# Lane attention with stacked one-pass score products, and a row normalisation moved to GpSimd

**Profile.** One profiled execution on the slowest core, in us unless ns is written; L12 is line 12 of the kernel. 1 busy time (PEld: TensorE's weight loads), 2 busy tenths in 40 slices (PEclk: granted clock), 3 DMA queues, 4 the chain that ended last, 5 costly groups with the idle time before them and its releaser, 6 DMA issues. The chain is left out here.

```text
span 3398.2 us, 52110 instructions
## 1 busy us (share of the span) xinstructions
PE 3209.0 (94%) x20924; PEld 2468.5 (73%) x20924; DVE 1418.4 (42%) x2020; ACT 893.4 (26%) x1233; POOL 347.8 (10%) x304
## 2 busy tenths in 40 slices
PE   7999569998999989999999799999999999999999
PEld 4555437777788866666666688888888888778877
DVE  6888688872200027887786322122221212300000
ACT  3333344332211125555454211111111111200000
POOL 2000000000000012332332101011111010000000
PEclk9999779998999989999999899999999999999999
DMA  6776512212421241221221522222222223643443
GB/s 142 151 153 135 191 59 72 75 63 93 137 74 56 74 136 65 87 92 74 86 87 50 182 96 95 94 100 87 100 89 97 96 92 127 214 144 97 144 139 104
DMA packets 341895, 361.09 MB, mean 106 GB/s; under 512 B 154624, under 2 KB 261744, under 8 KB 339840
## 3 DMA queue, kind: packets, MB, share of 16 engines
q1 hardware_dynamic: 338304, 356.28, 33.3%
q10 hardware_dynamic: 3456, 2.90, 0.3%
HBM read 215.23 MB, written 135.36 MB: 103 GB/s over the span
## 5 line engine op out<-in xcount | busy, mean ns | idle before, releaser
L2338 PE MATMUL g_ps<-g_xs,g_wt 128*128 128x512 f32 x4128 | 950.4, 391 | 0.0
L2338 PEld LDWEIGHTS g_ps<-g_xs,g_wt 128*128 128x128 f32 x4128 | 775.8, 189 | 160.3
L2397 PE MATMUL g_ps<-g_wd,g_h 128*128 128x512 f32 x2016 | 464.2, 393 | 6.8 <-DVE g_act_out L2254 3.5
L2397 PEld LDWEIGHTS g_ps<-g_wd,g_h 128*128 128x128 f32 x2016 | 381.7, 190 | 88.9 <-DMA g_h<-g_hidden 4.3
L2254 DVE SCALAR_TENSOR_TENSOR g_act_out<-g_ps,g_g,g_act_out 128x512 f32<-128x512 f32 (+1 forms) x88 | 66.1, 751 | 672.8 <-ACT g_act_out L2187 672.7
L2187 ACT ACTIVATE g_act_out<-g_ps 128x512 f32<-128x512 f32 (+1 forms) x88 | 52.6, 598 | 634.4 <-PE g_ps L2338 634.4
L1345 PE MATMUL kv_gps<-kv_xh,kv_wh 128*128 128x512 f32 x512 | 202.1, 395 | 1.0 <-DVE kv_xl L1290 1.0
L1345 PE MATMUL kv_gps<-kv_xh,kv_wl 128*128 128x512 f32 x512 | 199.9, 390 | 0.0
L1345 PE MATMUL kv_gps<-kv_xl,kv_wh 128*128 128x512 f32 x512 | 199.6, 390 | 0.0
L1068 PE MATMUL f_gps<-f_xt,f_qwh 128*128 128x256 f32 x1024 | 192.1, 288 | 1.4 <-DVE f_xt L919 1.4
L2127 POOL TENSOR_TENSOR g_wt<-g_raw,g_wt 128x1024 fp32r<-128x1024 f32 x43 | 102.9, 2393 | 854.1 <-ACT g_wt L2164 854.1
(11 more groups left out here) (270 smaller groups left out, 4320.8 us busy)
## 6 DMA issues: line engine op xcount, KB each, us to landing
g_h<-g_hidden SPq DMA_DIRECT2D x176, 256.0 KB, 2.6
g_hidden<-g_h SPq DMA_DIRECT2D x84, 512.0 KB, 2.7
kv<-kv_y SPq DMA_DIRECT2D x16, 1024.0 KB, 5.6
g_down<-g_raw SPq DMA_DIRECT2D x22, 512.0 KB, 2.8
g_raw<-g_down SPq DMA_DIRECT2D x22, 512.0 KB, 4.1
g_raw<-in_L_ffn_gate_w_dram SPq DMA_DIRECT2D x21, 512.0 KB, 3.9
g_raw<-in_L_ffn_up_w_dram SPq DMA_DIRECT2D x21, 512.0 KB, 3.9
g_raw<-in_L_ffn_down_w_dram SPq DMA_DIRECT2D x21, 512.0 KB, 4.0
```

Of the source, the lines that this page charges most:

```text
L2338: w = pe.matmul(gps[:, c % 2, m, :], wt[m][i][:, l, ks], xs[c][:, r, k, :], start=(k == 0 and a == 0), stop=(k == NK - 1 and a == 2))
L2397: w = pe.matmul(to, tile[:, p % RING, l, cols], wd[f][:, r, os], start=(f == 0 and a == 0), stop=False)
```

**Timings so far.**

| | before |
|---|---|
| time, median of 3 | 3404.05 us (3400.84 to 3405.44) |
| span of the profiled execution | 3398.2 us |
| busy: PE, PEld | 94%, 73% of the span |
| busy: DVE, ACT, POOL | 42%, 26%, 10% |
| projections, 1100 to 1150 us: PE, DVE busy | 50.00, 2.45 us of 50 |
| lane attention, 1400 to 1500 us: PE, DVE busy | 99.66, 81.40 us of 100 |
| the same: ACT, POOL busy; PE clock | 56.67, 28.16 us of 100; 1.00 |

**Reference program.**

```python
def interfere(x):
    return x + 0.1 * amp[0] * jnp.einsum('bhsdi,hij->bhsdj', x, interference)
qh, kh, vh = (interfere(qh), interfere(kh), interfere(vh))   # projections of x (q) and of the context (k, v)
scores = jnp.einsum('bhqdm,bhkdm->bhqkm', qh, kh) / math.sqrt(dk)
weights = jax.nn.softmax(scores, axis=3)
out = jnp.einsum('bhqkm,bhkdm->bhqdm', weights, vh)
out = jnp.transpose(out, (0, 2, 1, 3, 4)).reshape(b, s, dm)
return out @ Wo.T + bo                                        # x = x + tanh(g) * this; then the next row normalisation
```

**Change tried.** Each head and lane gets a stack of 48 rows in memory: 16 channels as high, high and low halves of the queries, and as high, low and high halves of the keys, so that one fp32r product over 48 rows gives the sum of three. The projections split the keys (ScalarE the high half, VectorE the low one) and the queries of the previous stage (ScalarE, GpSimd) and store each half to the places that it has in the stacks; the lane attention loads the stacks, four tiles a batch, and masks nothing. A step has eight products of 128 columns in place of two of 512. The normalised rows are made by GpSimd.

```diff
+COPIES = ((0, 0, 1), (0, 1, 0))
 # projections, SP
+            def store_keys(n, h):
+                wait_apart(sp, S["c1"], (S["gl"], NC * n + 2 * h + 2))
+                for j, part in enumerate(COPIES[1]):
+                    for a in range(2):
+                        to = qk[B // 2 * h:B // 2 * h + B // 2].rearrange("b n w a j r t -> n w a j r b t")
+                        sp.dma_start(to[n, 1, a, j], y[64 * a:64 * a + 64, 2 * h + part, :].rearrange("p (b t) -> p b t", t=P)
+                                     ).then_inc(kst[h], 16)
...
+            def store_queries(b, i):
+                wait_apart(sp, S["c1"], (S["ql"], b + 1))
+                for j, part in enumerate(COPIES[0]):
+                    for a in range(2):
+                        to = qk.rearrange("b n w a j r t -> b w a j r n t")
+                        sp.dma_start(to[b, 0, a, j], qs[64 * a:64 * a + 64, part, :].bitcast(F32).rearrange("p (n t) -> p n t", t=P)
+                                     ).then_inc(S["qst"], 16)
+
+            def step(n, i, key, batches):
+                if not isinstance(n, int) or n + 2 < NB:
+                    wait_apart(sp, S["c1"], (S["wld"], 16 * n + 32), (S["wp"], n + 1))
+                    load_w(n + 2, i)
+                for b, at in batches[0:1]:
+                    load_queries(b, at)
+                if key:
+                    store_keys(n, 0)
+                for b, at in batches[0:1]:
+                    store_queries(b, at)
+                for b, at in batches[1:]:
+                    load_queries(b, at)
+                if key:
+                    store_keys(n, 1)
+                for b, at in batches[1:]:
+                    store_queries(b, at)
+                if not key:
+                    store_values(n, i)
 # projections, VectorE
+            def key_rest(n, c):
+                wait_apart(dve, S["c1"], (S["ge"], NC * n + c + 1))
+                cols = bass.ts(c % 2, 512)
+                dve.scalar_tensor_tensor(out=y[:, c // 2 * 2 + 1, cols].bitcast(F32R), in0=gps[:, c, :], scalar=bmix[:, bass.ts(n, 1)],
+                                         in1=y[:, c // 2 * 2, cols], op0=ALU.add, op1=ALU.subtract).then_inc(S["gl"], 1)
...
+def stacked_loads(sp, tile, qk, b, r, done):
+
+    for a in range(2):
+        src = qk.rearrange("b (r n) w a j (d m) t -> b r a (j d) (n w) (m t)", n=2, m=4)
+        sp.dma_start(tile[64 * a:64 * a + 48].rearrange("p n w t -> p (n w) t").bitcast(F32), src[b, r, a]).then_inc(done, 16)
 # lane attention, SP
+            for r in range(1, 4):
+                stacked_loads(sp, qk[r], qk_in, 0, r, qkl[r])
             load_wo(4)
             load_wo(5)
...
 # lane attention, GpSimd
-                for c in range(NK):
-                    i = NK * b + c
-                    if not (first and c < 2):
-                        pool.wait_ge(S["s"], i - 1)
-                    pool.tensor_tensor(km[:, c % 2, :, :], um[:, :].unsqueeze(2).to_broadcast([P, M, P]),
-                                       kv[par][:, c, :].unsqueeze(1).to_broadcast([P, M, P]), ALU.mult).then_inc(S["km"], 1)
-                    if c == 1 and not first:
-                        residual(b - 1)
+                if not first:
+                    residual(b - 1)
...
                 pool.tensor_tensor(rstd[:, :], mv[:, 1:2], half[:, :], ALU.pow).then_inc(S["rstd"], 1)
+                wait_apart(pool, S["c1"], (S["rstd"], n + 1), *([] if isinstance(n, int) and n == 0 else [(S["ynout"], 16 * n)]))
+                pool.tensor_scalar(yn[:, :], y[:, :], mv[:, 0:1], rstd[:, 0:1], ALU.subtract, ALU.mult).then_inc(S["yn"], 1)
 # lane attention, VectorE
-                dve.tensor_scalar(yn[:, :], y[:, :], mv[:, 0:1], rstd[:, 0:1], ALU.subtract, ALU.mult).then_inc(S["yn"], 1)
 # lane attention, TensorE
-                pe.wait_ge(S["km"], NK * b + c + 1)
-                if c == 0:
-                    pe.wait_ge(S["ql"], 16 * b + 16)
-                for a in range(2):
-
-                    rows = slice(64 * a, 64 * a + 64)
-                    m = pe.matmul(rflat[:, sl, 512 * a:512 * a + 512], q[par][rows, c, :],
-                                  km[rows, c % 2, :, :].rearrange("p m t -> p (m t)"), start=True, stop=True)
+                if c % 2 == 0:
+                    pe.wait_ge(qkl[c // 2], 32 * b + 32)
+                tile = qk[c // 2]
+                for h in range(M):
+                    for a in range(2):
+
+                        rows = slice(64 * a, 64 * a + 3 * HD)
+                        m = pe.matmul(ring[:, sl, M * a + h, :], tile[rows, c % 2, 0, P * h:P * h + P],
+                                      tile[rows, c % 2, 1, P * h:P * h + P], start=True, stop=True)
```

**After the run.** The edit cost 0.6% of the run time.

The changed kernel takes 3420.7 us (median, 3417.37 to 3424.86) against 3402.45 us of the kernel before on the same chip: a ratio of 1.006, 95% interval 1.0044 to 1.0076. It is slower by about 18 us.

| stretch of the span, us | before | after | difference |
|---|---|---|---|
| up to the projections | 827.4 | 830.3 | +2.9 |
| projections | 423.9 | 450.6 | +26.7 |
| lane attention | 632.7 | 623.8 | -8.9 |
| last stage, to the end | 1514.2 | 1511.5 | -2.7 |
| span | 3398.2 | 3416.2 | +18.0 |

The account below looks back on a forecast made before the run. VectorE, level with TensorE, was taken to bound lane attention: about 5 us gained, against 2 to 4 us at its start and about 1 us at its end, with stores fitting; 3402 us, no change, between 3386 and 3430.

Parts of the forecast that it names:

- the lane attention 5 us faster: Lane attention: a step gains 0.08 us at most, in about four steps a batch; about 0.3 us a batch, 5 us over sixteen.
- stores in the projections that just fit: Projections: 24 MB of keys and 24 MB of queries stored where 8 MB of keys went, expected to fit the queues.
- The step that failed: Projections: a key step carries 5.5 MB instead of 1.5, about 230 GB/s and 0.8 of the queues, expected to fit.
- The rival it named: Projections: key steps do not fit, 3 us over in each of eight, giving 3428 us; slower had chance 0.32.
- VectorE as the limit of the lane attention: Lane attention: VectorE needs 2.95 us a step, so TensorE's possible 2.3 to 2.8 us cannot be used.
- the estimate of 0.3 to 0.8: Lane attention score product: eight one-pass products of 128 columns take 0.3 to 0.8 us instead of 1.06 us.
- The floor of 2.95 us: Lane attention: VectorE's time from one row maximum to the next with scores waiting, 1399.63 to 1402.58, its four instructions unchanged.
- The normalisation on GpSimd: Lane attention: moving it frees VectorE only while it waits for the projection, worth nothing; the final one lengthens by about 1 us.
- The start of the lane attention: First batch of lane attention: 2.4 MB of stacked loads go ahead of the output weights, costing 2 to 4 us.

**Why the prediction was wrong.**

**The forecast.** It said no change, 3402 us: the lane attention 5 us faster, a start and an end of that stage that cost 3 to 5 us, and stores in the projections that just fit. The kernel became 18 us slower, 3420.7 against 3402.45 us.

**The main cause: a load in the wrong place of SP's order.** The projections grew by 26.7 us (423.9 to 450.6 us), of which TensorE stood 20.6 us in three waits for the next weight block and 0.5 us in a fourth wait. Another 3.5 us are the slower clock behind the two waits of over 8 us (granted 0.83 and 0.80 in their 25 us windows), where 16 products take 3.78 us in place of 2.05; the last 2 us are small pieces, not split further. SP issues all these transfers one behind the other, in the order of its program. The load of a weight block comes behind all stores of the step before (a step is the work on one weight block), and those of the queries wait for a load, a copy on ScalarE and a subtraction on GpSimd. Where two query batches fall into one step, 24 stores of about 1 us each stand ahead of the load; in the step after it SP stood 9.4 and 7.8 us for the split of a batch. With only the load moved, ahead of the query stores and the second half of the key stores, and the same bytes and number of transfers, the waits for weights were gone, the projections took 428.1 us and the kernel 3400.29 us, 20.4 us less. How much of each wait is the stores' own time and how much SP's standing was not tried apart.

**The step that failed: the queue judged by its average.** The prediction put the cost of the new stores in the projections at nothing: it set 5.5 MB a key step against 1.5 MB at 0.22 of the queues, got 0.8, and took that to fit. The sum itself was low, the share was 0.91 to 0.95. But the key steps did fit, save for one wait of 3.5 us early on (943 to 947 us): between 950 and 1075 us TensorE ran without a wait. And with the load moved, the share there rose to 0.98 and TensorE still did not wait. What the prediction left out was the order: which transfer of a step somebody waits for, and what stands ahead of it. The diff showed it, the weight load at the head of a step and the query stores at the end of the step before. SP's timeline has the late load at 1090.66 us behind 24 stores. The Trainium skill, "DMA: Bandwidth & Descriptors" (Queues, rings and completion order), tells that on each DMA engine descriptors are consumed in ring order; no run here shows single rings.

**The rival it named had the right side and the wrong place.** Its strongest way to slower was that the key steps do not fit, 3 us over in each of eight, which would have been 24 us of steady loss. The measured loss has that size by chance: 3.5 us at an early key step, and 8.6 and 8.5 us at the change from keys to values. Ahead of the first, ScalarE made no copy for 20.7 us: it issued the stores of the low-rank stacks and then waited until they had landed, since the queries now use their tile (12.1 us before the change, the issuing alone). That this put SP late there is read from the trace and was not tried alone.

**VectorE as the limit of the lane attention: right, and its size too small.** The prediction said that TensorE's shorter score product (1.06 us before) cannot be spent, since VectorE needs 2.95 us a step. The product fell to 0.59 us, inside the estimate of 0.3 to 0.8, and a batch only from 37.6 to 36.8 us. With the row maximum taken over half the scores, 0.5 us less for VectorE in each step, TensorE's steps closed up to 2.56 us, a batch took 33.7 us and the kernel 3372.17 us, in one run. So the bound was the right one. The gain was 13.0 us over the batches where 5 were forecast. The floor of 2.95 us had been read from one step at the start of a batch; later steps go at 2.84. The kernel before already showed it: VectorE's subtraction starts 1.34 us after the maximum in the step that was read (1399.63 to 1400.97) and 1.26 us after it in a later one (1408.56 to 1409.82). On VectorE, the way from the first maximum behind the value turn to the last instruction of the sixth step fell from 17.6 to 17.1 us. That gives 0.5 us a batch, 8 us over sixteen. The rest, 0.27 us a batch, was no part of the forecast: it lies in the output projection, whose products follow at 0.227 us in place of 0.233 us for most of it. Why these are faster was not found.

**The normalisation on GpSimd: right that it gains nothing, wrong in its price at the end.** With it back on VectorE, a batch stayed at 36.8 us and the kernel at 3420.13 us. At the end of the stage the prediction allowed 1 us; it was 3.6 us (8.7 to 12.3 us from the last result to the next stage); 3.0 of them are that GpSimd takes 3.79 us for the rows that VectorE does in 0.81 us.

**The start of the lane attention: 2 to 4 us forecast, size not settled.** From the stage's start to the first normalisation it took 98.6 us before the change and 99.0 us after it. With two blocks of output weights loaded ahead of two of the stacks, ScalarE's wait for these weights was gone and the first normalisation came 2.2 us earlier. Executions with the same order of loads differ by more than that (99.0 to 107.7 us), and the time, 3420.09 us, did not show it.

**What to carry to other kernels.**

When a change adds transfers to a queue that is issued in order, list for each step who waits for which transfer and what stands ahead of it; a load that the next step waits for goes ahead of stores that wait for a round trip through other engines. An average share of the queues under 1 says nothing on that: here 0.98 cost no wait in the right order, and in the wrong one TensorE waited 8.5 us behind a stretch at 0.60. And where an engine is busy 99% of a stage, time a step of the next engine too, from many steps and not one, before its saving is counted.

**What the runs showed of the hardware.**

- One GpSimd pass over 128x1024 with a subtraction and a multiplication by a value per partition took 3.79 us; VectorE's took 0.81 us.
- In the kernel before, the same VectorE pass took 0.81 us at the end of the stage and up to 1.58 us (the median of all 16 is 1.43 us) where GpSimd's key mask ran beside it. With the mask gone and the pass back on VectorE it took 0.81 us each of 16 times. The Trainium skill, "SBUF — State Buffer" (Who interferes with whom), has such a pass in VectorE's two-port modes compete with GpSimd for a shared pair of ports. The traces agree as far as the two ran at the same time; they do not show the ports.

```profile
L1810 DVE TENSOR_SCALAR early_wraw<-early_wraw,a_mv,a_rstd x16: 811/813/814, 1388.6 to 1905.7; 128x1024 f32<-128x1024 f32 x16
```

That is VectorE's pass in the kernel with the normalisation put back (ns, least, median and most).

- Eight one-pass products of 48 rows by 128 columns, on two halves of the rows in turn, took 0.59 us in all, 74 ns each, with a weight load for each.
